# Product rows loaded back by batches, VectorE's attention order, the recurrence's offset on ScalarE and one indirect transfer per expert tile, together

## The diff under test

Four parts. In `attention`, VectorE's operations of one step are put in another order, and the addition of the epsilon to the variance, with GpSimd's power behind it, is done one step later. In `run_experts`, GpSimd waits for `y_copied` (one count per expert tile) before each scatter from the sixth on, and before each gather of the first half from the fifth on. In `memory_products`, each stored group of four tiles (eight sequences) is loaded back to the recurrence's room within the stage, and the four big loads of `memory_recurrence` are gone. In `memory_recurrence`, the three operations on the offset go from VectorE to ScalarE, ScalarE's scaling of a column comes ahead of `var_new`, and the squared length is made in one VectorE operation instead of two, with the constant added as the bias of the square root.

```diff
--- before.py
+++ after.py
@@ -430,7 +430,7 @@
                             k_ex[:, t.slot(2), b, :, :],
                             kt[:, t.slot(2), b * S:(b + 1) * S].unsqueeze(1).to_broadcast([P, 4, S]),
                             k["head_mask4"][:, :].unsqueeze(2).to_broadcast([P, 4, S]), ALU.mult).then_inc(keys_expanded, 1)
-                t = i + -2
+                t = i + -3
                 if t.exists():
                     pool.wait_ge(var_ready, t.count())
                     if t.after(4):
@@ -694,6 +694,14 @@
                     if t.after(1):
                         dve.wait_ge(o_ready, t.count(less=1))
                     dve.reciprocal(rden[:, :], b_den).then_inc(inverse_ready, 1)
+                t = i + -3
+                if t.exists():
+                    dve.wait_ge(mean_ready, t.count())
+                    if t.after(4):
+                        dve.wait_ge(rstd_ready, t.count(less=4))
+                    dve.tensor_scalar(ve[:, t.slot(4), :], mv[:, t.slot(4), 1:2], LN_EPS, None, ALU.add).then_inc(var_ready, 1)
+                t = i + -1
+                if t.exists():
                     dve.wait_ge(inverse_ready, t.count())
                     if t.after(1):
                         dve.wait_ge(y_ready, t.count(less=1))
@@ -711,6 +719,12 @@
                     if t.after(4):
                         dve.wait_ge(y_normed, t.count(less=4))
                     dve.tensor_tensor(r[:, t.slot(4), :], b_y, xr[:, t.slot(2), :], ALU.add).then_inc(summed, 1)
+                t = i + -2
+                if t.exists():
+                    dve.wait_ge(summed, t.count())
+                    if t.after(1):
+                        dve.wait_ge(mean_ready, t.count(less=1))
+                    dve.bn_stats(stats[:, :], r[:, t.slot(4), :]).then_inc(stats_ready, 1)
                 t = i + 1
                 if t.exists():
                     dve.wait_ge(top_ready, t.count())
@@ -721,19 +735,13 @@
                         .then_inc(shifted, 1)
                 t = i + -2
                 if t.exists():
-                    dve.wait_ge(summed, t.count())
-                    dve.bn_stats(stats[:, :], r[:, t.slot(4), :]).then_inc(stats_ready, 1)
                     dve.wait_ge(stats_ready, t.count())
                     if t.after(4):
                         dve.wait_ge(y_normed, t.count(less=4))
                     settle(dve, passed_dve)
                     dve.bn_aggr(mv[:, t.slot(4), :], stats[:, :]).then_inc(mean_ready, 1)
-                    dve.wait_ge(mean_ready, t.count())
-                    if t.after(4):
-                        dve.wait_ge(rstd_ready, t.count(less=4))
-                    dve.tensor_scalar(ve[:, t.slot(4), :], mv[:, t.slot(4), 1:2], LN_EPS, None, ALU.add).then_inc(var_ready, 1)
             if not f:
-                skewed(dve, step, 4, 2, peeled=8)
+                skewed(dve, step, 4, 3, peeled=8)
             else:
                 half_way(dve, step, 4, 3, Tile, middle, lambda: f.route(dve, back, 0), peeled=8)
                 f.route(dve, back, 1)
@@ -881,8 +889,12 @@
     def scatter(self, pool, xs, t):
 
         for r in range(self.K):
-            pool.indirect_dma_start(xs[t // HALF], bass.IndirectOffsetOnAxis(ap=self.dest[:, r, t:t + 1], axis=0), self.x_all[:, t, :], None)\
-                .then_inc(self.scattered, 16)
+            self.scatter_one(pool, xs, t, r)
+
+    def scatter_one(self, pool, xs, t, r):
+
+        pool.indirect_dma_start(xs[t // HALF], bass.IndirectOffsetOnAxis(ap=self.dest[:, r, t:t + 1], axis=0), self.x_all[:, t, :], None)\
+            .then_inc(self.scattered, 16)
 
     def route(self, dve, counts, h):
 
@@ -1073,7 +1085,11 @@
         @block.gpsimd
         def _(pool):
             for t in range(HALF, NT):
-                f.scatter(pool, xs, t)
+                for m in range(K):
+                    turn = K * (t - HALF) + m
+                    if turn > 4:
+                        pool.wait_ge(y_copied, turn - 4)
+                    f.scatter_one(pool, xs, t, m)
             pool.wait_ge(f.scattered, 16 * K * NT)
 
             def root(g):
@@ -1093,6 +1109,9 @@
                 rows = ys[0:MID * P, :] if g < N_G // 2 else ys
                 for n in range(4):
                     for m in range(K):
+                        turn = K * (4 * g + n) + m
+                        if g < N_G // 2 and turn > 3:
+                            pool.wait_ge(y_copied, MID + turn - 3)
                         pool.indirect_dma_start(yg[:, g % 4, n, m, :], None, rows,
                                                 bass.IndirectOffsetOnAxis(ap=f.source[:, m, 4 * g + n:4 * g + n + 1], axis=0))\
                             .then_inc(gathered[g % 4], 16)
@@ -1264,7 +1283,7 @@
 N_MEM = float(F * D)
 
 
-def memory_products(nc, stage, k, x_in, a, rows_out, k_all, v_all, qt_all, eta_col, w_out_t):
+def memory_products(nc, stage, k, x_in, a, rows_out, room, k_all, v_all, qt_all, eta_col, w_out_t):
 
 
 
@@ -1316,6 +1335,8 @@
                              "vt_copied", "g_ready", "row_copied", "row_ready"))
         x_v = x_in.rearrange("(g n p) d -> g p n d", p=P, n=4)
         rows_v = rows_out.rearrange("(g n p) r -> g p n r", p=P, n=4)
+        batch_v = rows_out.rearrange("(g b t) r -> g b (t r)", b=8, t=S)
+        rows_back = sem("rows_back")
         passed_pe = sem("passed_pe")
         kind = Eights
         block = mk.block()
@@ -1329,15 +1350,22 @@
                     sp.wait_ge(row_ready, t.count())
                     sp.wait_ge(row_copied, t.count())
                     sp.dma_start(rows_v[n], row[:, slot, :, :]).then_inc(stored[slot], 16)
+                t = i + -5
+                if t.exists() and t.c % 4 == 3:
+                    n, slot, uses = four(t)
+                    sp.wait_ge(stored[slot], uses * 16)
+                    sp.dma_start(room[bass.ds(n * 8, 8), 0:S * ROW], batch_v[n]).then_inc(rows_back, 16)
                 t = i + 11
                 if t.exists() and t.c % 4 == 0:
                     n, slot, uses = four(t)
                     if t.after(8):
                         sp.wait_ge(xs_ready, t.count(less=5))
                     sp.dma_start(x[:, slot, :, :], x_v[n]).then_inc(loaded[slot], 16)
-            skewed(sp, step, 11, 1, kind)
+            for c in range(-11, NT + 5):
+                step(kind(0, c))
             for s in stored:
                 sp.wait_ge(s, 16 * NT // 8)
+            sp.wait_ge(rows_back, 16 * NT // 4)
 
         @block.gpsimd
         def _(pool):
@@ -1527,7 +1555,7 @@
             skewed(dve, step, 4, 1, kind)
 
 
-def memory_recurrence(nc, stage, k, rows_in, room, coef, offset):
+def memory_recurrence(nc, stage, k, room, coef, offset):
 
 
 
@@ -1544,23 +1572,14 @@
         quad = sb("quad", [P, S])
         common = sb("common", [P, S])
         cv, row, wt, half_gain, gain = (sb(n, [P, S]) for n in ("cv", "row", "wt", "half_gain", "gain"))
-        sv_neg2, p_n, p2_n, dd = (sb(n, [P, S]) for n in ("sv_neg2", "p_n", "p2_n", "dd"))
-        v = {n: sb(n, [P, 1]) for n in ("off", "off_new", "var", "var_new", "var_eps", "var_eps_new", "r2c", "half", "eps", "pm", "cross2", "u", "r2", "h2", "rho", "rho2_even", "rho2_odd",
+        sv_neg2, p_n, p2_n, dd, vv_neg = (sb(n, [P, S]) for n in ("sv_neg2", "p_n", "p2_n", "dd", "vv_neg"))
+        v = {n: sb(n, [P, 1]) for n in ("off", "off_new", "var", "var_new", "var_eps", "var_eps_new", "r2c", "half", "eps", "pm", "cross2", "u", "h2", "rho", "rho2_even", "rho2_odd",
                                         "gg", "vm_neg2", "wsv2", "h", "mm", "kv_neg2")}
         v = {n: t[:, :] for n, t in v.items()}
-        N_CHUNK = 4
-        loaded = [sem(f"rows_loaded{i}") for i in range(N_CHUNK)]
         step_sem, root_asked, root_ready = sem("steps"), sem("root_asked"), sem("root_ready")
         cleared, h2_ready, new_terms, scaled_terms = sem("cleared"), sem("h2_ready"), sem("new_terms"), sem("scaled_terms")
-        gained, quad_done = sem("gained"), sem("quad_done")
-        rows_v = rows_in.rearrange("(b t) r -> b t r", t=S)
+        gained, quad_done, offsets = sem("gained"), sem("quad_done"), sem("offsets")
         block = mk.block()
-
-        @block.sync
-        def _(sp):
-            n = S // N_CHUNK
-            for i in range(N_CHUNK):
-                sp.dma_start(g[:, i * n:(i + 1) * n, :], rows_v[:, i * n:(i + 1) * n, :]).then_inc(loaded[i], 16)
 
         @block.gpsimd
         def _(pool):
@@ -1570,24 +1589,26 @@
 
         @block.scalar
         def _(act):
-            act.wait_ge(loaded[0], 16)
-            act.wait_ge(loaded[1], 16)
-            act.wait_ge(loaded[2], 16)
-            act.wait_ge(loaded[3], 16)
             act.wait_ge(cleared, 1)
             for t in range(S):
                 rest = S - 1 - t
                 act.wait_ge(root_asked, 2 * t + 1)
-                act.sqrt(coef[:, t:t + 1], v["r2c"]).then_inc(root_ready, 1)
```

(44 more changed lines are left out.)

## The computation

```python
x = _layernorm(x + attn0(x))            # causal, 16 heads of 8
x = _layernorm(x + xattn0(x, ctx))      # cross attention, masked
x = _layernorm(x + ffn0(x))             # 8 experts, top 2, silu(h1) * h2, F = 256
x = _layernorm(x + attn1(x))            # returns x + out of the memory below
x = _layernorm(x + xattn1(x, ctx))      # per sequence: gelu(x ctx^T) ctx
x = _layernorm(x + ffn1(x))             # 8 experts, top 1, relu, DFF = 512

# attn1: k, q = phi(rmsnorm(x) W^T), v = rmsnorm(x) Wv^T; per sequence, 64 steps:
def step(M, kv):                        # M is 64 x 128
    k_t, v_t = kv
    v_pred = jnp.einsum('bf,bfd->bd', k_t, M)
    surprise = jnp.linalg.norm(v_t - v_pred, axis=-1, keepdims=True)
    delta = k_t[:, :, None] * v_t[:, None, :]
    M = M + eta_c[None, :, None] * surprise[:, :, None] * delta
    return (_ln2(M), None)              # mean and variance over all of M
```

## Baseline

| | before |
|---|---|
| median of 3 runs | 2293.24 us (2287.78 to 2295.0) |
| profiled execution | 2289.75 us, span 2288.0 us |
| granted TensorE clock, mean | 0.812 |
| busy: TensorE, VectorE, ScalarE, GpSimd | 60%, 63%, 46%, 44% |
| GpSimd indirect transfers, scatters to `tokens_by_expert` | x192, mean 1004 ns |
| GpSimd indirect transfers, gathers of `expert_outputs` | x192, mean 963 ns |
| TensorE idle over the recurrence | 303.6 us |
| self attention, 40 to 330 us | VectorE busy 261.67 us, TensorE 266.95 us of 290 |
| cross attention, 380 to 700 us | VectorE busy 248.74 us, TensorE 268.80 us of 320 |

### Its profile

The page is one execution under the profiler, slowest core; times in us unless marked ns, Lnnn a source line. Parts: engine busy times, 40 slices in busy tenths (PEclk is TensorE's granted clock), DMA queues, the critical chain, the costliest instruction groups (busy, mean ns, idle before and its releaser), DMA issues. The chain is left out here.

```text
span 2288.0 us, 60852 instructions
## 1 busy us (share of the span) xinstructions
PE 1371.9 (60%) x18328; PEld 1122.7 (49%) x18383; DVE 1446.8 (63%) x5174; ACT 1063.6 (46%) x3074; POOL 999.5 (44%) x1543
## 2 busy tenths in 40 slices
PE   6999957899777216976620699400001786549760
PEld 4777745677566116976620477300001665349760
DVE  4999964788777302435444466399997677524555
ACT  4777734677565104744410355243334565326430
POOL 3666643455487671034456244111111456640346
PEclk9999987999899657988865799755555998779985
DMA  1222222211121112223322112300000422212232
GB/s 44 72 73 70 73 66 61 75 51 51 41 69 60 53 52 66 83 80 90 87 69 64 51 59 68 135 1 1 1 1 15 140 77 67 65 50 69 74 88 69
DMA packets 219236, 141.80 MB, mean 62 GB/s; under 512 B 22316, under 2 KB 207190, under 8 KB 218582
## 3 DMA queue, kind: packets, MB, share of 16 engines
q1 hardware_dynamic: 206806, 114.94, 17.3%
q0 software_dynamic: 12288, 25.19, 3.6%
HBM read 75.92 MB, written 55.67 MB: 58 GB/s over the span
## 5 line engine op out<-in xcount | busy, mean ns | idle before, releaser
L1124 PE MATMUL ffn_run_up_ps<-ffn_run_xt,ffn_run_w_now 128*128 128x128 f32 x1792 | 267.1, 297 | 180.2 <-ACT ffn_run_w_now L1150 84.1
L1124 PEld LDWEIGHTS ffn_run_up_ps<-ffn_run_xt,ffn_run_w_now 128*128 128x128 f32 x1792 | 241.1, 209 | 196.2 <-ACT ffn_run_xt L1149 104.7
L1096 POOL DMA_INDIRECT ffn_run_yg<-expert_outputs,ffn_source x192 | 184.9, 963 | 268.0 <-DMA expert_outputs<-ffn_run_y 204.9
L884 POOL DMA_INDIRECT tokens_by_expert<-ffn_x_all,ffn_dest x192 | 192.7, 1004 | 71.8 <-issue 45.0
L1223 DVE TENSOR_TENSOR ffn_run_h<-ffn_run_up_ps,ffn_run_act 128x256 f32<-128x256 f32 x144 | 60.9, 423 | 208.7 <-ACT ffn_run_act L1157 119.7
L1133 PE MATMUL ffn_run_y_ps<-ffn_weights,ffn_run_h 128*128 x1216 | 183.1, 287 | 0.8 <-DVE ffn_run_y L1239 0.4
L1843 PE MATMUL mixer_m_ps<-mixer_mine,mem_state_coef 128*64 128x64 f32 x4 | 0.5, 334 | 303.6 <-DVE mixer_off_in L1984 303.6
L1133 PEld LDWEIGHTS ffn_run_y_ps<-ffn_weights,ffn_run_h 128*128 128x128 f32 x1216 | 164.8, 204 | 1.2 <-issue 1.2
L1569 POOL TENSOR_TENSOR recur_rho<-recur_var_eps_new,k_half 128x1 f32<-128x1 f32 x64 | 34.7, 542 | 267.8 <-DVE recur_var_eps_new L1659 267.8
L1843 PEld LDWEIGHTS mixer_m_ps<-mixer_mine,mem_state_coef 128*64 128x64 f32 x4 | 0.3, 205 | 303.7 <-DVE mixer_ones L1982 303.7
L1150 ACT COPY ffn_run_w_now<-ffn_weights 128x512 f32 x224 | 139.6, 623 | 0.0
(11 more groups left out here) (367 smaller groups left out, 4840.5 us busy)
## 6 DMA issues: line engine op xcount, KB each, us to landing
ffn_run_x<-tokens_by_expert SPq DMA_DIRECT2D x56, 256.0 KB
expert_outputs<-ffn_run_y SPq DMA_DIRECT2D x56, 256.0 KB, 2.4
tokens_by_expert<-fill_zeros SPq DMA_DIRECT2D x144, 64.0 KB, 1.6
memory_rows<-products_row SPq DMA_DIRECT2D x16, 390.0 KB, 3.8
ffn_weights<-memory_rows SPq DMA_DIRECT2D x4, 1560.0 KB, 9.8
self_x<-in_x SPq DMA_DIRECT2D x64, 64.0 KB, 1.8
self_xr<-in_x SPq DMA_DIRECT2D x64, 64.0 KB, 1.9
x<-self_y SPq DMA_DIRECT2D x64, 64.0 KB, 1.5
```

Of the source, the lines that this page charges most:

```text
L884: pool.indirect_dma_start(xs[t // HALF], bass.IndirectOffsetOnAxis(ap=self.dest[:, r, t:t + 1], axis=0), self.x_all[:, t, :], None)\
L1096: pool.indirect_dma_start(yg[:, g % 4, n, m, :], None, rows, bass.IndirectOffsetOnAxis(ap=f.source[:, m, 4 * g + n:4 * g + n + 1], axis=0))\
L1124: mm = nc.tensor.matmul(up_ps[t.slot(2)][:, c * P:(c + 1) * P], w_now[:, t.slot(2), c * P:(c + 1) * P], xt[:, t.slot(2), :], start=True, s ...
```

## Timing with the edit

Run time went down by 6.8%.

| | before | after |
|---|---|---|
| median | 2288.71 us (8 runs) | 2133.22 us (8 runs, 2130.23 to 2137.09) |
| ratio | | 0.9319, 95% interval 0.9306 to 0.9333 |
| span of the profiled run | 2288.0 us | 2133.7 us |
| granted TensorE clock, mean | 0.812 | 0.836 |

The account below looks back on a forecast made before the run. Experts held up by back-to-back indirect transfers, recurrence by VectorE, loading back by VectorE's wait, attention by small waits: 88 + 25 + 11 + 20 = 144 us off 2293 gives 2149 us; likeliest 2155, 8 in 10 between 2100 and 2220 us.

Parts of the forecast that it names:

- 88 us in the experts: Expert stages: about 160 transfers spread by the new waits, each saving 0.55 us, 88 us in all.
- 25 in the recurrence: Recurrence: three VectorE operations go to ScalarE, two merge; about 0.45 us in some 50 steps, 25 us saved.
- 11 in the loading back: Between products and recurrence: of VectorE's 23.41 us wait only the last group's store and load stay; 11 us saved.
- 20 in attention: Attention: VectorE's 0.19 us wait and two smaller ones go; 0.15 us counted on each of 128 tiles, 20 us.
- The main cause: Experts: while GpSimd issues indirect transfers back to back, the whole pipeline nearly stands still; 88 us to be saved.
- 0.9 us a transfer: Experts: cost of each back-to-back transfer, from a window of 100 matmuls in 20 us beside nine transfers.
- The lone transfer's price of 0.35 us: Experts: a transfer issued alone costs about 0.35 us, as the pipeline has a tile of slack between its engines.
- The other side: Slower case: a lone transfer costs 1.4 us, VectorE's order and ScalarE detour gain nothing; 69 us added, 2362 us; chance 0.02.

Follow-up runs that it names:

- trains of four: Changed kernel with the waits for y_copied kept only at every fourth transfer; 2164.08 us, ratio 0.9486 where the whole change has 0.9319.

## Afterwards

### Why the prediction was right, and which terms were not

The forecast was 2155 us, between 2100 and 2220 us, as a sum of 88 us in the experts, 25 in the recurrence, 11 in the loading back and 20 in attention. Measured were 2133.22 us, ratio 0.9319, with 133, 16, 5 and 0 us. The main cause was named rightly and its size was too small; the three smaller terms were all too large. That the total came within 22 us is in part luck: 45 us too little in the experts stood against 35 us too much in the other three.

- **The main cause.** While GpSimd issues indirect transfers one behind the other, 0.30 us apart, TensorE's signals to ScalarE and VectorE come late (17.4, 27.8 and 31.1 us in one step) and the expert tiles stand still; the new waits break these trains up. The prediction had the standstill and not what is late; a signal from ScalarE to VectorE took 0.04 us in the same stretch. With the waits alone the kernel took 2146.53 us against 2281.73 us, 135 of the 155 us. The pause (or the fill of a scratch tile that made it) is what counts, not the tie to the tiles and not the data: with 0.82 us between the scatters and no wait on any tile, 418 matmuls ran in 50 us beside 28 transfers, as against 420 with none and 39 in 60 us beside 47 unspaced ones, and the kernel took 2180.53 us against 2282.06 us with the scatters alone spaced. With one byte in 32 the unspaced scatters held the tiles up as before (2283.02 us beside 2281.73 us).
- **The term that was mis-sized: 0.9 us a transfer.** This price came from a window in which the transfers went in eights. In the train of 64 at the start of the first experts it is 1.18 us, since three tiles passed in 60 us. The price is higher in longer trains: 0.43 us in trains of four, 0.9 in eights, 1.18 in the long one. Only trains of one to three and of four were compared at one rate (0.32 and 0.43 us); the eights were gathers in another stretch. The first experts gained 97.1 us and the second 36.0 us, where the sum had 68 and 19.
- **The lone transfer's price of 0.35 us.** The trace after has 0.32 us, but not for the reason given. A lone transfer costs nothing (the spaced scatters); what is left shows beside transfers that still leave in twos and threes, because the tiles they wait for end close together: there ScalarE starts up to 1.97 us after both the product and its own work have ended, beside the spaced scatters 0.04 us. In the second experts, whose tile takes 1.96 us and so leaves a pause by itself, 338 matmuls ran in 40 us beside 19 transfers, against 347 in 40 us without a transfer.
- **The recurrence, 25 us expected, 16.2 gained.** A middle step fell from 4.95 to 4.66 us, not by 0.45 us. Taking the first two operations from VectorE gave 0.11 and 0.12 us. The third gave 0.07 us, as 0.19 us now lie between its neighbours. The product with the third factor folded in holds VectorE for 0.18 us instead of 0.13, and the merged length for 0.19 us where the two operations had taken 0.26. Over all 63 steps from root to root it is 0.26 us a step (272.35 to 256.03 us). The count of operations was right and the price of an operation with two scalars was not.
- **The loading back, 11 us expected, 4.8 gained.** VectorE's idle time went from 23.4 to 19.9 us, and 1.3 us came from within the products. The step that failed is that only the last group's store and load would stay. A group's load is issued behind the next group's store, so two loads stay. They run one behind the other, nearly 7 us each, as eight packets of 49,920 bytes; SyncE waits 12.5 us for the landing. The change of stage, 2.7 us, then stands behind the load.
- **Attention, 20 us expected, nothing gained.** The 0.15 us a tile held in self attention, where TensorE becomes the limit (8.6 us in 64 tiles, 0.13 each; between 40 and 320 us VectorE waits 14.6 us for TensorE, 1.1 before). In cross attention it gained nothing in the steps ahead and lost in the last ones, in which GpSimd issues two scatters in each: 154.0 us instead of 142.3, and 147.8 us in a second profile with the new order. With the old order there alone, the late steps took 142.6 us. There the old order had settled into a step of 5.96 us with the transfers always at the same point; the new one moves the waits for TensorE under the transfers, one of them 2.06 us long and ending about with the issue. That this shift is the reason is read from the trace, and no run isolates it.
- **The other side.** The way to a slower kernel was a lone transfer that costs 1.4 us. It costs nothing here.

### What to carry to other kernels

Indirect transfers that GpSimd issued one right after the other held up TensorE's signals to the engines that wait for its products, and each cost more in longer trains; let a pause, 0.8 us long here, stand between two of them, and look at how evenly a wait really spaces them. Price a cost that comes in trains from a window with trains of the same length. When an operation is merged into another, price the merged one by a row of its own kind, and when a load is cut into parts and moved ahead, look at which parts are still issued after the last result, into how few packets each falls, and what now stands behind it.

### What the runs showed of the hardware that was not expected

- ScalarE started 17.4 us after the matmul that it waited for had ended, beside unspaced transfers and with the DMA engines 13% busy, while a signal from ScalarE to VectorE took 0.04 us; with the bytes cut to one in 32 (3% busy, 2 GB/s) TensorE stood still just as long.
- 0.5 us more between transfers took their cost from 1.18 us each to none that can be seen: 28 transfers of 64 KB in 50 us beside a TensorE at its full clock and 96% busy.
- While the tiles are held up TensorE's granted clock falls to 0.50, its lower level, and the eight matmuls of a tile's first product take 2.05 us instead of 1.06, so each stop is paid again in the matmuls right after it.
- A load of 390 KB into eight partitions moves as eight packets, 6.7 to 7.1 us each for the last group, and landed 12.8 us after its issue; the four big loads of 1560 KB each, issued from 1462.11 us on, had all landed when VectorE started 17.8 us later.
- Small VectorE operations in the recurrence follow each other at 0.13 us, those with two per-partition scalars at 0.18 to 0.19 us.
